# Windowed attention on one core: units of one head from each of four row bands, and the first expert's weights prepared earlier

## The chip, the cores and the metric

The kernel runs on one core of a Trainium2 chip. The metric is device time in microseconds (us) of that core; three runs of the kernel before took 1263.97 to 1266.13 us, with a median of 1265.67. A profile of one execution stands beside them.

## What is computed

`x` has 4096 tokens of 256 floats. `xn = layernorm(x)`; the result is `x + attention(xn) + experts(xn)`, all in float32. The attention part, cut to what matters (16 heads of 16, window 64):

```python
Q, K, V = heads(xn @ wq), heads(xn @ wk), heads(xn @ wv)
# per block of 64 queries: the 64 keys before it and its own 64 keys
mask = (j > i) & (j <= i + 64) & (block > 0 or j >= 64)      # i in 0..63, j in 0..127
p = softmax(where(mask, Qb @ Kw.T / 4, -inf))
local = p @ Vw
remote = softmax(masked(GQ @ GK.T / 4)) @ GV @ r_out_w         # 8 heads, 64 pooled latents
out = (sigmoid(Q.gate_l) * local + sigmoid(Q.gate_r) * remote) @ w_out
```

The experts are eight gated feed-forward layers of width 1024: expert 0 takes every token, and each token goes to one more, the best of experts 1 to 7.

## The kernel before

Three blocks follow one another. The first normalizes the tokens, transposes them, computes router logits and runs attention with the routing beside it (to 592.7 us in the profile). The second runs experts 1 to 7 over 38 tiles of 128 gathered tokens, the third expert 0 over all tokens. Engines wait for one another through semaphores that the program names.

Attention is a hand-written software pipeline over **steps** k = 0 to 165 (`steps`, L261), each engine's program written out step by step. A query tile has 128 queries; a **super tile** has four of them, 512 queries (`NS` = 8). A tile has five units (`unit`, L211): four **plain units** of four heads each and one **latent unit** (number -1), so a super tile has 20 steps. For unit k:

- PE computes the scores in step k (L577 to L594). A plain unit goes in two halves of two heads, one 32-row band of `qt` and `kt`/`ka` each: 128 queries against 192 keys (`KW`), two heads per PSUM bank in one of the banks 0 to 2, which rotate. `s_rd` counts halves that DVE has read.
- DVE takes the scores with the mask into `sub` and their maximum into `mx` (L905), in step k.
- ACT computes the exponentials into `prob` with their sums (L1028), in step k.
- DVE makes the factor `fs` of sum and gate (L932, L934) in step k+1; POOL scales `prob` by it (`scale`, L428, L436).
- PE transposes `prob` in step k+3, six transposes into banks 4 and 5 (L608 to L612); ACT copies bank 4 to `pt1` (L1003), DVE bank 5 to `pt2` (L915).
- PE multiplies by the values in step k+4: four matmuls with `v3` (L679) and two with `vp` (L682), 128 columns each, into 32-row groups of bank 6.

The 192 keys of a tile are its own 128 and 64 of the tile before. POOL's `keys` (L418) brings them into `ka` and the head of `kt`; SP's `values` (L302) copies half tiles of `v3` into `vp` by DMA. A latent unit has four transposes (L605) and four matmuls with `gvp` into four row groups of bank 7 (L664).

Between these stand, once per tile, three tail operations of PE (L623, L628, L634) with their evictions on DVE (L880, L876, L871) and ACT, and on the steps 2 to 19 of a super tile one half of a projection of the next super tile (`piece`, L232; `project`, L521, into bank 3), evicted by ACT or DVE. The last super tile has no projections. In the first 12 steps DVE also computes the routing.

When POOL has scaled the last unit, it loads and prepares the weights of the first expert (L463 to L478): they are cast to fp32r (`w13h`, `w2h`) and the rest of the split is subtracted out (`w13l`, `w2l`). All engines meet at the end of the block; the second block begins after that.

Of the kernel before, what the change touches and what calls it, by code (L numbers as in the profile page):

```python
# [13 lines left out]
P = 128  # L14
D = 256
# [21 lines left out]
def moe_block(nc, x, wq, wk, wv, wgq, wgk, wgv, r_out, gate_l, gate_r, w_out, wr_t, w1_t, w3_t, w2_t, out):  # L37
# [7 lines left out]
    with ExitStack() as ctx:  # L45
# [24 lines left out]
        with ExitStack() as over:  # L70
# [15 lines left out]
            prob1, prob2 = [o(f"prob{j}", [P, 4, KW]) for j in (1, 2)]  # L86
            remg = o("remg", [P, D])
            assert used + 2 * KD * NW + 8 * SW + 4 * (W + SW) + 8 * KW + D <= 2 * wn
# [3 lines left out]
        with ExitStack() as over:  # L92
# [12 lines left out]
            proj_ps proj_a proj_d prev_k win_k gate_e s_ps s_rd p_exp f_mul f_rdy p_sc rt_rd pt_ps pt_a pt_d pv  # L105
# [27 lines left out]
        with att:  # L133
# [22 lines left out]
            mask = sa("mask", [P, 2, 2, KW])  # L156
# [5 lines left out]
            ka = sa("ka", [P, 2, 2, SUP, KW])  # L162
            gqt = sa("gqt", [P, 2, SW])
            v3 = sa("v3", [P, 2 * SUP, H // 2, 3, HD])
            vp = sa("vp", [P, 2 * SUP, H // 2, 2 * HD])
# [4 lines left out]
            units = wraw[:].rearrange("p k n -> p (k n)").rearrange("p (j c k) -> p j c k", j=3, c=4)  # L170
            sub = [units[:, j] for j in range(2)]
            prob = [units[:, 2], prob1[:], prob2[:], sa("prob3", [P, 4, KW])[:]]
# [3 lines left out]
            pt2 = [sa(f"pt2_{j}", [P, 256]) for j in range(2)]  # L176
# [29 lines left out]
            HV = 9  # L206
# [7 lines left out]

            def halves(k):

                return k // UN * HV + (0, 2, 3, 5, 7)[k % UN], (1 if k % UN == 1 else 2)

            def plain(k):

                return k - (k + UN - 2) // UN
# [61 lines left out]
            with blk as block:  # L283
                @block.sync
                def _(sp):
# [16 lines left out]
                    def values(n):  # L302
# [28 lines left out]
                    for k in range(12, NT * UN + 1):  # L331
# [5 lines left out]
                        if r_ == 0 and 0 < s_ < NS and SUP * s_ + 3 < NT - 1:  # L337
                            values(SUP * s_ + 3)
# [7 lines left out]
                def _(g):  # L346
# [16 lines left out]
                    G.memset(vp[:].rearrange("p a g v -> p (a g v)"), 0.0)  # L363
# [5 lines left out]
                    G.memset(mask[:], 0.0)  # L369
# [10 lines left out]
                    late = mask[:, :, 1, :]  # L380
                    ch.link(G.affine_select(out=late, in_=late, compare_op=ALU.is_gt, fill=NEG, base=0,
                                            pattern=[[0, 2], [1, KW]], channel_multiplier=-1))
                    ch.link(G.affine_select(out=late, in_=late, compare_op=ALU.is_ge, fill=NEG, base=W,
                                            pattern=[[0, 2], [-1, KW]], channel_multiplier=1))

# [80 lines left out]
                    for a_, w_ in enumerate((w1v, w3v)):  # L466
                        G.dma_start(first13[:, :, a_, :], w_[0]).then_inc(m["stage0"], 16)
# [972 lines left out]
```

## Time and profile before

| | |
|---|---|
| median of 3 runs | 1265.67 us |
| the profiled execution | 1265.27 us, its span 1263.5 us (1.8 us lie around it) |
| busy in the span | PE 1194.1 us (95%), DVE 682.9 (54%), ACT 586.9 (46%), POOL 511.7 (40%) |
| granted TensorE clock, mean | 0.977 of full speed |
| first scores of attention | 72.36 us |
| last addition of attention into acc | 592.29 us, 0.42 long |
| first instruction of the second block on POOL | 624.12 us |

The page also cuts the span into 40 slices: PE is at 9 tenths or more in nearly all, except the start and one slice near 600 us (1 tenth), where POOL is busy and no other engine is.

PE records a float32 matmul as two records; x counts in the rows below are records. Matmuls are pipelined, so an engine's time for a group is best read from the start of the group to the start of the next.

### The profile page before, as it was taken

The numbers are of one execution on the slowest core, as the hardware profiler recorded it, in microseconds if no ns is written. First come the engines' busy times: TensorE is split into PE (matmuls) and PEld (weight loads), VectorE is DVE, ScalarE is ACT, GpSimd is POOL, SyncE is SP. The second block draws the span as 40 slices with busy tenths as digits, with TensorE's granted clock in tenths as the row PEclk, the third lists the DMA queues.
The fourth block names the chain that finished last, engine by engine and source line by source line (L and its number), as shares of the span: only waits on it lengthen the run. The fifth ranks groups of instructions, "written<-read, shape, count | busy, mean of one in ns | idle before, by whom it ended". The sixth has DMA issues, their size and how long they took to land. (4 is left out here: it accounts for less than half of the span.)

```text
span 1263.5 us, 25837 instructions
## 1 busy us (share of the span) xinstructions
PE 1194.1 (95%) x8452; PEld 985.1 (78%) x8453; DVE 682.9 (54%) x2302; ACT 586.9 (46%) x1751; POOL 511.7 (40%) x388
## 2 busy tenths in 40 slices
PE   5998999999999999997199999999999899999998
PEld 5966777777777777775188898898888788888887
DVE  6578777777777777674033333333334344444444
ACT  3355777686877777785022222222222233333332
POOL 7033787545454545455560550633632111111110
PEclk9978999999999999999599999999999999999999
DMA  8560323000000000001232303223220111111110
GB/s 250 200 178 7 84 90 85 14 10 2 10 2 10 2 10 2 16 2 67 97 118 93 125 29 129 75 78 129 88 69 17 42 51 51 50 50 50 50 33 17
DMA packets 81221, 78.37 MB, mean 62 GB/s; under 512 B 37744, under 2 KB 70640, under 8 KB 80880
## 3 DMA queue, kind: packets, MB, share of 16 engines
q1 hardware_dynamic: 67312, 39.54, 10.9%
q0 software_dynamic: 9600, 33.56, 7.7%
q10 hardware_dynamic: 4224, 4.19, 1.0%
q8 instruction: 46, 0.75, 0.3%
q14 instruction: 39, 0.32, 0.1%
HBM read 48.51 MB, written 26.74 MB: 60 GB/s over the span
## 5 line engine op out<-in xcount | busy, mean ns | idle before, releaser
L436 POOL TENSOR_TENSOR prob<-prob,fs 128x768 f32<-128x768 f32 (+1 forms) x120 | 165.9, 1382 | 168.5 <-DVE fs L934 137.7
L905 DVE CUSTOM_DVE_ANT_0 wraw<-bank,mask 128x192 f32<-128x192 f32 x512 | 152.8, 354 | 92.0 <-PE bank L592 89.8
L1028 ACT ACTIVATE prob<-wraw,mx 128x192 f32<-128x192 f32 x384 | 170.0, 449 | 3.5 <-DVE mx L905 2.8
L1184 PE MATMUL bank<-weights,fxh 128*128 x608 | 168.0, 398 | 1.3 <-DVE fxl L1236 1.2
L1340 PE MATMUL bank<-exh,weights 128*128 128x512 f32 x512 | 159.1, 392 | 2.8 <-PEq L1072 2.8
L1003 ACT COPY xts<-bank 128x512 f32<-128x512 f32 x160 | 93.7, 586 | 124.8 <-PE bank L612 111.6
L1184 PEld LDWEIGHTS bank<-weights,fxh 128*128 128x128 f32 x608 | 112.4, 190 | 23.3 <-issue 1.9
L1322 POOL DMA_INDIRECT gat<-yg_rows,slot x32 | 30.4, 949 | 242.8 <-DVE acc L1402 203.0
L1241 DVE TENSOR_TENSOR hs<-sl,bank 128x512 f32<-128x512 f32 x76 | 52.3, 688 | 136.7 <-ACT sl L1108 136.6
L1203 PE MATMUL bank<-weights,hth 128*128 x608 | 112.1, 285 | 2.2 <-DVE htl L1248 2.2
L1340 PEld LDWEIGHTS bank<-exh,weights 128*128 128x128 f32 x512 | 96.3, 189 | 22.8 <-issue 3.0
L1108 ACT ACTIVATE sl<-bank 128x512 f32<-128x512 f32 x76 | 45.5, 599 | 146.4 <-PE bank L1184 146.4
L1340 PE MATMUL bank<-exl,weights 128*128 128x512 f32 x256 | 100.3, 392 | 0.0
L1374 ACT ACTIVATE esl<-bank 128x512 f32<-128x512 f32 x64 | 38.3, 598 | 132.8 <-PE bank L1340 132.8
L1203 PEld LDWEIGHTS bank<-weights,hth 128*128 128x128 f32 x608 | 92.8, 188 | 2.5 <-issue 2.4
L1184 PE MATMUL bank<-weights,fxl 128*128 x304 | 94.3, 392 | 0.0
L1113 ACT CAST hth<-bank 128x512 fp32r<-128x512 f32 x76 | 40.9, 591 | 114.8 <-PE bank L1192 114.8
L1355 PE MATMUL bank<-weights,ehh 128*128 128x256 f32 x512 | 92.4, 283 | 0.0
L1203 PE MATMUL bank<-weights,htl 128*128 x304 | 85.2, 280 | 0.0
L592 PE MATMUL bank<-ka,qt 32*128 32x192 f32 x512 | 80.1, 379 | 1.7 <-DVE wraw L900 1.0
L679 PE MATMUL bank<-xts,v 128*32 128x128 f32 x1024 | 81.6, 281 | 0.0
L1355 PEld LDWEIGHTS bank<-weights,ehh 128*128 128x128 f32 x512 | 80.4, 192 | 0.6
(236 smaller groups left out, 2764.6 us busy)
## 6 DMA issues: line engine op xcount, KB each, us to landing
st<-in_w_t POOLq DMA_DIRECT2D x21, 1024.0 KB, 8.0
xg_rows<-zrow SPq DMA_DIRECT2D x1, 4864.0 KB, 17.1
xin<-xg_rows SPq DMA_DIRECT2D x38, 128.0 KB, 2.0
yg_rows<-ysb SPq DMA_DIRECT2D x38, 128.0 KB, 1.7
acc<-in_x SPq DMA_DIRECT2D x8, 512.0 KB, 5.2
xn_rows<-xn_t ACTq DMA_DIRECT2D x8, 512.0 KB, 3.7
xn_cols<-xnt SPq DMA_DIRECT2D x1, 4096.0 KB, 11.9
xn_t<-xn_rows SPq DMA_DIRECT2D x32, 128.0 KB, 2.1
```

The costliest lines, as they stand in the source:

```text
L436: G.tensor_tensor(pv_, pv_, f_.rearrange("p (h o) -> p h o", o=1).broadcast_to([P, h_, n_]), ALU.mult).then_inc(m["p_sc"], 1)
L592: last_ = T.matmul(dst[:, KW * o:KW * o + KW], qt[32 * j:32 * j + 32, b, o, g2, P * i:P * i + P], keys, start=True, stop=True)
L679: T.matmul(dst[q], v3[:, i, 2 * u + q, o:o + 2, :].rearrange("p c d -> p (c d)"), pt1[n % 2][:, P * (2 * q + o):P * (2 * q + o) + P], star ...
L905: ins = V.tensor_tensor_reduce(sub[k % 2][:, c, :], bank[(h + q) % 3][:, KW * o:KW * o + KW], mask[:, 0 if (it is None and t == 0) else 1, ...
L1003: A.copy(pt1[n % 2], bank[4][:]).then_inc(m["pt_a"], 1)
L1028: ins = A.activation(prob[k % 4][:, c, :], sub[k % 2][:, c, :], ACT.Exp, scale=-1.0, bias=mx[k % 2][:, c:c + 1], accum_out=sm[k % 4][:, c: ...
L1108: A.activation(sl[:, q, :], bank[2 * q][:], ACT.Silu).then_inc(m["silu"], 1)
L1184: last_ = T.matmul(bank[2 * q + ab][:], st_[:, k, :], wt[:, bass.ds(par, 1), k, ab, 512 * q:512 * q + 512].rearrange("p o f -> p (o f)"), ...
L1203: last_ = T.matmul(bank[6][:, 0:D], st_[:, P * c:P * c + P], wt[:, bass.ds(par, 1), c, :].rearrange("p o n -> p (o n)"), start=(n == 0), s ...
L1241: V.tensor_tensor(hs[:, 512 * q:512 * q + 512], sl[:, q, :], bank[2 * q + 1][:], ALU.mult).then_inc(m["h_sb"], 1)
L1340: last_ = T.matmul(bank[2 * (c % 2) + ab][:], wt[:, B0, k, ab, P * c:P * c + P], xs[:, k, :], start=(n == 0), stop=(n == 3 * KD - 1))
L1355: last_ = T.matmul(bank[4 + t][:, 0:D], hs_[:, c, P * t:P * t + P], wt[:, B0, c, :], start=(c == 0 and i_ == 0), stop=(c == FT - 1 and i_ ...
```

## The change

A plain unit becomes one head from each of the four row bands. Each block of 64 queries gets its own 128 keys, as in the reference: the scores are eight matmuls (four bands, two column halves of 64 queries) into the banks 0 to 3, one bank per band, and each of the four heads has 128 columns instead of 192. The values come in two matmuls of 64 query columns per head, from `vs` (the half tile before and the first half) and `v3`. `ka`, `vp`, `pt2` and `win_k` are gone, projections go to bank 5. The scores no longer rotate over banks: PE waits for the maxima of the unit before. POOL prepares expert 1's weights inside the last super tile, in pieces of 1024 columns between the scalings.

```diff
-            units = wraw[:].rearrange("p k n -> p (k n)").rearrange("p (j c k) -> p j c k", j=3, c=4)
+            units = wraw[:].rearrange("p k n -> p (k n)")[:, 0:16 * P].rearrange("p (j c k) -> p j c k", j=4, c=4)
...
-                        src, to = v3[W:P, n % (2 * SUP)], vp[:, (n + 1) % (2 * SUP)]
-                        sp.dma_start(to[0:W, :, 0:HD], src[:, :, 0, :]).then_inc(prev_v[n % 4], 16)
-                        sp.dma_start(to[W:P, :, HD:], src[:, :, 2, :]).then_inc(prev_v[n % 4], 16)
+                        here, nxt = n % (2 * SUP), (n + 1) % (2 * SUP)
+                        sp.dma_start(vs[W:P, here], v3[0:W, here]).then_inc(prev_v[n % 4], 16)
+                        sp.dma_start(vs[0:W, nxt], v3[W:P, here]).then_inc(prev_v[n % 4], 16)
...
-                        G.tensor_copy(ka[:, b, :, :, 0:P], kt[:, b, :, W:].rearrange("p g (i k) -> p g i k", i=SUP))
-                        if s_:
-                            G.tensor_copy(kt[:, b, :, 0:W], kt[:, 1 - b, :, SW:]).then_inc(m["win_k"], 1)
-                            g.wait_ge(m["win_k"], s_)
-                        G.tensor_copy(ka[:, b, :, :, P:], kt[:, b, :, 0:SW].rearrange("p g (i k) -> p g i k", i=SUP)[:, :, :, 0:W]).then_inc(m["prev_k"], 1)
+                        G.tensor_copy(kt[:, b, :, 0:W], kt[:, 1 - b, :, SW:]).then_inc(m["prev_k"], 1)
...
+                    F0 = NU * (NS - 1) + 1
+                    def first(j):
+                        if j == 0:
...
+                            for a_, w_ in enumerate((w1v, w3v)):
+                                G.dma_start(first13[:, :, a_, :], w_[0]).then_inc(m["stage0"], 16)
+                        if j == 9:
+                            g.wait_ge(m["st_done"], 4)
+                            G.dma_start(first2[:], w2v[0]).then_inc(m["stage0"], 16)
+                        if 5 <= j < 13:
+                            k_, a_, lo = (j - 5) // 4, (j - 5) // 2 % 2, (j - 5) % 2
+                            hi_ = w13h[:, 0, k_, a_, :]
+                            if lo:
+                                g.wait_ge(m["st_done"], j - 5)
+                                G.tensor_tensor(w13l[:, 0, k_, a_, :], first13[:, k_, a_, :], hi_.bitcast(F32), ALU.subtract).then_inc(m["st_done"], 1)
+                            else:
+                                g.wait_ge(m["stage0"], 32)
+                                G.tensor_copy(hi_, first13[:, k_, a_, :]).then_inc(m["st_done"], 1)
+                        if 14 <= j < 18:
...
                     for k in range(1, NT * UN + 1):
                         scale(k - 1)
+                        if F0 <= k < F0 + 18:
+                            first(k - F0)
...
-                                await_(pe, m["s_rd"], it, 8 * HV, h + q - 2)
-                                dst = bank[(h + q) % 3]
-                                    g2, j = u // 2, 2 * (u % 2) + q
-                                    for o in range(2):
-                                        keys = ka[32 * j:32 * j + 32, b, g2, i, :] if o == 0 else kt[32 * j:32 * j + 32, b, g2, P * i:P * i + KW]
-                                        last_ = T.matmul(dst[:, KW * o:KW * o + KW], qt[32 * j:32 * j + 32, b, o, g2, P * i:P * i + P],
-                                                         keys, start=True, stop=True)
+                            if k:
+                                pe.wait_ge(m["s_rd"], 2 * k)
+                                g2, o = u // 2, u % 2
+                                for w_ in range(2):
+                                    c0 = P * i + W * w_
+                                    for j in range(4):
+                                        last_ = T.matmul(bank[j][W * w_:W * w_ + W, 0:P], qt[32 * j:32 * j + 32, b, o, g2, c0:c0 + W],
+                                                         kt[32 * j:32 * j + 32, b, g2, c0:c0 + P], start=True, stop=True)
...
-                            last_ = project(p, bank[3], (part,))
+                            last_ = project(p, bank[5], (part,))
...
-                                for o in range(2):
-                                    for q in range(2):
-                                        T.matmul(dst[q], v3[:, i, 2 * u + q, o:o + 2, :].rearrange("p c d -> p (c d)"),
-                                                 pt1[n % 2][:, P * (2 * q + o):P * (2 * q + o) + P], start=(o == 0), stop=False)
-                                for q in range(2):
-                                    last_ = T.matmul(dst[q], vp[:, i, 2 * u + q, :], pt2[n % 2][:, P * q:P * q + P], start=False, stop=True)
+                                g2, o = u // 2, u % 2
+                                for w_, v_ in enumerate((vs, v3)):
+                                    for j in range(4):
+                                        last_ = T.matmul(bank[6][32 * j:32 * j + 32, P * g2 + W * w_:P * g2 + W * w_ + W],
+                                                         v_[:, i, 4 * g2 + j, o:o + 2, :].rearrange("p c d -> p (c d)"),
+                                                         pt1[n % 2][:, P * j + W * w_:P * j + W * w_ + W], start=(o == 0 and w_ == 0), stop=(o == 1 and w_ == 1))
...
-                                    for o in range(2):
-                                        c = 2 * q + o
-                                        ins = V.tensor_tensor_reduce(sub[k % 2][:, c, :], bank[(h + q) % 3][:, KW * o:KW * o + KW],
-                                                                     mask[:, 0 if (it is None and t == 0) else 1, o, :], -HD ** -0.5, 3.0e38,
-                                                                     ALU.add, ALU.min, mx[k % 2][:, c:c + 1])
-                                    ins.then_inc(m["s_rd"], 1)
-                            V.tensor_copy(pt2[n % 2][:], bank[5][:, 0:256]).then_inc(m["pt_d"], 1)
+                                for c in range(4):
+                                    ins = V.tensor_tensor_reduce(sub[k % 2][:, c, :], bank[c][:, 0:P], mask[:, 0 if t == 0 else 1, :],
+                                                                 -HD ** -0.5, 3.0e38, ALU.add, ALU.min, mx[k % 2][:, c:c + 1])
+                                    if c % 2:
+                                        ins.then_inc(m["s_rd"], 1)
```

On PE, a step of the first super tile before: the values of one unit, the scores of another, the transposes of a third (bank is PSUM, xts holds pt1, wraw and prob the units' probabilities; q_... are the semaphores waited for).

```order
L679 MATMUL bank<-xts,v 32x128 [waits q_pt_d,q_pt_a]
L679 MATMUL bank<-xts,v 32x128 x3
L682 MATMUL bank<-pt_1,vp 32x128 x2
L592 MATMUL bank<-ka,qt 128x192 [waits q_s_rd]
L592 MATMUL bank<-kt,qt 128x192
L592 MATMUL bank<-ka,qt 128x192 [waits q_s_rd]
L592 MATMUL bank<-kt,qt 128x192
L610 MATMUL bank<-ident,prob 128x128 [waits q_pt_d,q_pt_a,q_p_sc]
L611 MATMUL bank<-ident,prob 128x128
L612 MATMUL bank<-ident,prob 128x128
```

The last three rows stand there once more. Now, at the same place:

```order
L677 MATMUL bank<-xts,vs 32x64 [waits q_pt_a]
L677 MATMUL bank<-xts,vs 32x64 x3
L677 MATMUL bank<-xts,v 32x64 x4
L600 MATMUL bank<-kt,qt 64x128 [waits q_s_rd]
L600 MATMUL bank<-kt,qt 64x128 x7
L611 MATMUL bank<-ident,prob 128x128 [waits q_pt_a,q_p_sc]
L611 MATMUL bank<-ident,prob 128x128 x3
```

Eight smaller matmuls each for values and scores, four transposes for six, and one wait for the whole unit's scores where there were two for halves.

On POOL in the last super tile, from the first piece of the weights on, with the change (before, only scalings stand here):

```order
L459 CAST weights<-first 128x1024
L422 TENSOR_TENSOR prob<-prob,fs 128x512
L456 TENSOR_TENSOR weights<-first,weights 128x1024
L422 TENSOR_TENSOR wraw<-wraw,fs 128x512
L459 CAST weights<-first 128x1024
L422 TENSOR_TENSOR wraw<-wraw,fs 128x512
L456 TENSOR_TENSOR weights<-first,weights 128x1024
L422 TENSOR_TENSOR prob<-prob,fs 128x512
L450 DMA first<-in_w_t 128x8x256
L459 CAST weights<-first 128x1024
L422 TENSOR_TENSOR prob<-prob,fs 128x512
L456 TENSOR_TENSOR weights<-first,weights 128x1024
```

Casts and subtractions that stood behind the last scaling now alternate with the scalings of the last super tile.

## Rows read from the trace of the kernel before

**Rows 1.** Stretches: us; busy of PE, PEld, DVE, ACT, POOL; clock; DMA share, GB/s.

```profile
310.67:374.51 63.84, 63.59 (x567) 47.09 (x564) 45.74 (x211) 47.86 (x175) 31.88 (x25) 1.00 0.05 6
...
533.08:572.84 39.76, 39.76 (x385) 28.74 (x382) 31.34 (x156) 32.38 (x121) 20.73 (x15) 1.00 0.01 2
74.40:115.00 40.60, 34.22 (x202) 24.29 (x201) 36.90 (x136) 21.12 (x77) 15.24 (x13) 0.75 0.46 141
...
80.00:90.00 10.00, 9.57 (x36) 6.74 (x37) 9.59 (x37) 4.89 (x19) 3.05 (x3) 0.50 1.04 348
```

**Rows 2.** Waits, 200 to 500 us: total us, times, longest.

```profile
ACT xts L1003 <- PE bank L612: 65.5, 60, 2.2
```

**Rows 3.** PE in order of time, 310 to 322 us: start, us, what, idle before.

```profile
310.32 0.43 PE L664 MATMUL bank<-xts,gvp 128*32 128x128 f32 x8
310.67 0.39 PE L584 MATMUL bank<-lmask,ident_b 128*128 128x512 bf16 x1
...
316.49 0.63 PE L679 MATMUL bank<-xts,v 128*32 128x128 f32 x8
...
317.27 0.60 PE L592 MATMUL bank<-ka,qt 32*128 32x192 f32 x4
...
318.13 0.33 PE L610 MATMUL bank<-ident,prob 128*128 128x128 f32 x1
...
318.84 0.38 PE L628 MATMUL bank<-ident,mix 128*128 128x128 f32 x2
...
321.19 0.66 PE L605 MATMUL bank<-ident,prob 128*128 128x128 f32 x4
321.68 1.03 PE L634 MATMUL bank<-ow,mixt 128*128 128x256 f32 x4
```

**Rows 4.** DVE and ACT in order of time, 315 to 322 us.

```profile
318.33 0.36 DVE L905 CUSTOM_DVE_ANT_0 wraw<-bank,mask 128x192 f32<-128x192 f32 x1 [0.62 <-PE bank L592]
318.62 0.08 DVE L905 DVE_READ_ACCUMULATOR2_ANT mx<- 128x1 f32 x1
...
319.45 0.42 DVE L915 COPY pt<-bank 128x256 f32<-128x256 f32 x1
...
319.10 0.59 ACT L1003 COPY xts<-bank 128x512 f32<-128x512 f32 x1 [0.93 <-PE bank L612]
319.58 0.38 ACT L1016 COPY remg<-bank 128x256 f32<-128x256 f32 x1
```

**Rows 5.** PE in order of time, 61 to 62.5 us.

```profile
61.55 0.56 PE L544 MATMUL bank<-pool_t,wraw 128*128 128x64 f32 x4
61.94 0.66 PE L546 MATMUL bank<-wraw,pool_t 128*128 128x128 f32 x4
```

**Rows 6.** POOL in order of time, 578 to 625 us.

```profile
578.96 1.04 POOL L436 TENSOR_TENSOR wraw<-wraw,fs 128x512 f32<-128x512 f32 x1 [1.19 <-DVE fs L930]
...
595.39 3.59 POOL L469 CAST weights<-first 128x4096 fp32r<-128x4096 f32 x1 [6.56 <-DMA first<-in_w_t]
599.07 8.80 POOL L471 TENSOR_TENSOR weights<-first,weights 128x4096 fp32r<-128x4096 f32 x1
...
614.29 1.89 POOL L475 CAST weights<-first 128x2048 fp32r<-128x2048 f32 x1 [5.22 <-DMA first<-in_w_t]
616.26 4.49 POOL L477 TENSOR_TENSOR weights<-first,weights 128x2048 fp32r<-128x2048 f32 x1
624.12 0.09 POOL L1135 MEMSET gtick<- 1x1 f32 x1 [3.37 <-POOLq L283]
```

**Rows 7.** DVE in order of time, the end of attention.

```profile
592.29 0.42 DVE L871 TENSOR_TENSOR acc<-bank,acc 128x256 f32<-128x256 f32 x1 [1.22 <-PE bank L634]
```

**Rows 8.** PE in order of time: six transposes near 80 us; a pause at 328 us.

```profile
79.76 0.47 PE L610 MATMUL bank<-ident,wraw 128*128 128x128 f32 x1
...
80.95 0.78 PE L518 MATMUL bank<-xh,wh 128*128 128x512 f32 x1
...
328.37 0.40 PE L518 MATMUL bank<-wh,xh 128*128 128x288 f32 x1 [0.25 <-ACT gsg L990]
```

More of the change, by code:

```diff
@@ L213, in unit @@
                 return k // UN, (0, -1, 1, 2, 3)[k % UN]
[L215 to L221, printed above, removed]
             def tail(k, r):
@@ L336, in _ @@
                             values(SUP * (s_ + 1) + (r_ - 14) // 2)
-                        if r_ == 0 and 0 < s_ < NS and SUP * s_ + 3 < NT - 1:
+                        if r_ == 0 and 0 < s_ < NS:
                             values(SUP * s_ + 3)
@@ L439, in _ @@
                     split(0)
-                    keys(0)
                     g.wait_ge(m["xt_act"], NS)
@@ L448, in scatter @@
                             G.indirect_dma_start(xg_rows, bass.IndirectOffsetOnAxis(slot[:, t:t + 1], 0), tl[t % 4], None).then_inc(sc_out[t % 4], 16)
+                    w1v, w3v, w2v = by_rows(w1_t), by_rows(w3_t), by_rows(w2_t)
+                    F0 = NU * (NS - 1) + 1
+                    def first(j):
+                        if j == 0:
+                            g.wait_ge(m["proj_ps"], NPC * NS)
+                            g.wait_ge(m["s_ps"], NU * (NS - 1))
+                            g.wait_ge(m["xt_out"], 16)
+                            for q in range(4):
+                                g.wait_ge(sc_out[q], 16 * (NT // 4))
+                            for a_, w_ in enumerate((w1v, w3v)):
[13 more added lines that the diff above has]
+                        if 14 <= j < 18:
+                            c_, lo = 4 * ((j - 14) // 2), (j - 14) % 2
+                            hi_ = w2h[:, 0, c_:c_ + 4, :]
+                            if lo:
+                                g.wait_ge(m["st_done"], j - 6)
+                                G.tensor_tensor(w2l[:, 0, c_:c_ + 4, :], first2[:, c_:c_ + 4, :], hi_.bitcast(F32), ALU.subtract).then_inc(
+                                    m["st_done" if j < 17 else "w_split"], 1)
+                            else:
+                                g.wait_ge(m["stage0"], 48)
+                                G.tensor_copy(hi_, first2[:, c_:c_ + 4, :]).then_inc(m["st_done"], 1)
@@ L596, in step @@
                         n = k - LT
                         if 0 <= n < NT * UN:
-                            u = unit(n)[1]
                             pe.wait_ge(m["p_sc"], n + 1)
@@ L666, in step @@
                             else:
-                                pe.wait_ge(m["pt_d"], plain(n) + 1)
                                 if u == 0:
@@ L910, in step @@
-                        n = k - LT
-                        if 0 <= n < NT * UN and unit(n)[1] >= 0:
-                            if n > 1:
-                                v.wait_ge(m["pv"], n - 1)
-                            v.wait_ge(m["pt_ps"], n + 1)
-                            V.tensor_copy(pt2[n % 2][:], bank[5][:, 0:256]).then_inc(m["pt_d"], 1)
+                            if k > 1:
+                                v.wait_ge(m["p_exp"], k - 1)
+                            v.wait_ge(m["s_ps"], k + 1)
@@ L1019, in step @@
                             u = unit(k)[1]
[L1020 to L1029 removed]
+                            if u < 0:
+                                a.wait_ge(m["s_rd"], 2 * k + 2)
+                                ins = A.activation(prob[k % 4].rearrange("p a b -> p (a b)"), sub[k % 2].rearrange("p a b -> p (a b)"),
+                                                   ACT.Exp, scale=HD ** -0.5)
+                            else:
+                                for c in range(4):
+                                    if c % 2 == 0:
+                                        a.wait_ge(m["s_rd"], 2 * k + c // 2 + 1)
+                                    ins = A.activation(prob[k % 4][:, c, :], sub[k % 2][:, c, :], ACT.Exp, scale=-1.0, bias=mx[k % 2][:, c:c + 1],
+                                                       accum_out=sm[k % 4][:, c:c + 1])
                             ins.then_inc(m["p_exp"], 1)
```

135 lines of the change are left out of this document (46 added, 89 removed).

## The prediction

> **What bounds the kernel now.** I read the stretches first, then the waits, then TensorE's order of time. The attention loop starts at 72 us and ends with the last addition to acc at 592.71 us [rows 7]. In a steady super tile (four query tiles, 63.84 us) PE is busy 63.59 us, ACT 47.86, DVE 45.74, POOL 31.88 [rows 1]; in the last super tile, which has no projections, three tiles take 39.76 us, 13.25 each, with PE busy throughout [rows 1]. The waits agree: between 200 and 500 us ACT waits 65.5 us for L612's transposes, that is for PE [rows 2]. So PE's own work is the time of attention, but for the first 12 steps (74.4 to 115 us), where DVE computes the routing and is busy 36.90 of 40.60 us [rows 1]. After attention PE is idle for 32 us while POOL alone prepares expert 1's weights [rows 1, 6]. The experts (624 to 1263.5 us) are not touched by the change.
>
> **One plain unit on PE, before.** It reads as differences of starts [rows 3]: values times weights 317.27 - 316.49 = 0.78 us, scores 318.13 - 317.27 = 0.86, six transposes 318.84 - 318.13 = 0.71. Together 2.35.
>
> **One plain unit, after.** Four transposes take 321.68 - 321.19 = 0.49 (L605) [rows 3]; so two more cost 0.22, 0.11 for a record of 128 columns, 0.86 ns a column.
>
> Scores: today two row bands run side by side (eight records of 192 columns, 0.16 each, would take 1.3 us one by one, and the group takes 0.86), each with four records in turn. That leaves 0.86 - 4 x 0.16 = 0.22 for filling and the switch to the next group. The change gives eight places (four bands by two column halves) with two records of 128 columns each, 0.11 apiece: 2 x 0.11 + 0.22 = 0.44 if all eight run side by side. If the two halves of a band take turns it is 0.66, if still only two run at once 1.10. No row has bands and column groups at once; the nearest is L664, where all four column groups do run together (eight records of 128 columns in 310.67 - 310.32 = 0.35 us) [rows 3]. I take 0.44 and keep 0.66 for the range.
>
> Values: four column groups with four records of 64 columns each. L664's 0.35 is 2 x 0.11 + 0.13. If a record shrinks with its columns (0.055), it is 4 x 0.055 + 0.13 = 0.35; if it keeps a floor, the only short records of the trace, L544 with 64 columns, stand (61.94 - 61.55)/4 = 0.10 apart [rows 5], and it is 0.13 + 4 x 0.10 = 0.53. L544 loads 128 columns of weights for each record, the new form 32, so I take 0.38, near the low end.
>
> The Trainium skill ("TensorEngine Tiling (Array Packing)", Instruction Overhead) speaks against cutting 128 columns into two of 64: each matmul carries some 60 cycles of overhead, and a dimension that is already small should not be divided. By that rule the values would cost about 0.1 us more per unit, an estimate from that page, or some 13 us in all.
>
> Sum: 0.44 + 0.49 + 0.38 = 1.31 instead of 2.35, **1.04 us less per unit**, 16.6 per super tile of 16 such units. PE alone would need 63.59 - 16.6 = 47.0. With the slow ends (0.66 and 0.53, 1.68) the unit saves 0.67, the super tile 10.7.
>
> **The others, and the new wait.** ACT: its copies of 512 and 256 columns take 0.59 and 0.38 [rows 4], 0.82 ns a column; 64 columns fewer per exponential save 0.053, for 64 heads 3.4: ACT needs 47.86 - 3.4 = 44.5. DVE: a masked maximum repeats every 318.62 - 318.33 = 0.28 for 192 columns [rows 4], about 0.21 for 128 (1.04 ns a column, 0.08 fixed, if the columns' share is the 0.20 that the accumulator's 0.08 leaves); 64 x 0.07 = 4.5, and the copies of pt2 (0.42 x 16 = 6.7) vanish: 34.5. POOL's scaling falls as 128x768 becomes 128x512, and it is far from the bound. Small copies of keys vanish, the V copies move to whole rows; both lie beside PE's work with steps to spare.
>
> Scores get one set of banks (0 to 3) where three rotated. PE may write the scores of unit k+1 only when DVE has read all of unit k; behind that wait stand the transposes of k-2 and everything later on PE. The loop: scores begin to first maximum was 318.33 - 317.27 = 1.06 [rows 3, 4], less the 0.42 by which the scores shrink, 0.64; four maxima 0.92; a handover of about 0.1. That is 1.65 per step, against an average step of 47.0/20 = 2.35, so it binds only in steps with little other PE work. But PE (47.0) and ACT (44.5) are now near each other and both uneven: PE steps run from 1.3 (no projection) to about 3, ACT's from 1.2 (latent unit) to about 3 (a query projection to evict), and PE waits for ACT's copies and evictions. Adding up the larger of the two step by step gives about 52. Between 47.0 and 52 I take 50.8: **13 us saved in each of the six steady super tiles, 78 us**.
>
> **First super tile.** The 12 routing steps save DVE's share only, nine plain units with 4 x 0.07 + 0.42 = 0.7: 6.3. The other eight steps save 13 x 8/20 = 5. I take 9, since not all of DVE's share lies on the path.
>
> **Last super tile.** Its steps take 13.25/5 = 2.65 now. POOL gets the weights: casts and subtractions that took 3.59, 8.80, 1.89 and 4.49 us [rows 6] come in 12 pieces, 18.8 us, one after a scaling each, plus 13 scalings of 1.04 [rows 6] and the handovers: about 34 us over 13 steps, 2.6 a step, so there PE and ACT wait for POOL and little is won. The seven other steps win about 0.6 each, 4 in all. I take 3, for the clock's sake (below). The transfers are issued five steps, some 12 us, ahead; today POOL waits 6.56 and 5.22 us for them [rows 6].
>
> **The gap.** Between acc's last addition and POOL's first instruction of the next block lie 624.12 - 592.71 = 31.4 us [rows 6, 7]. POOL's subtraction ends at 616.26 + 4.49 = 620.75, so 3.4 of it is the passage from block to block and stays; **28 us** go, if POOL is done before attention is, which the sum above allows with about two steps to spare. The new block starts with a paused PE either way.
>
> Sum: 78 + 9 + 3 + 28 = 118. The profiled execution took 1265.27 us (0.4 below the median of the three runs, 1265.67): 1265.3 - 118 = **1147 us**.
>
> **Rivals.**
> (a) *The two halves of a band take turns, and short records have a floor* (1.68 per unit). PE needs 52.9 per super tile, with some waits about 56: 8 x 6 + 6 + 2 + 28 = 84 saved, **1181**. For it: no row shows both kinds of tile at once. Against: L664 and L592 show each kind running together. 0.17.
> (b) *Waits hardly cost anything*: PE's 47.5 is reached: 16.3 x 6 + 12 + 5 + 28 = 143, **1122**. For it: three units lie between transposes and scores. Against: PE and ACT are level, and one set of banks couples them tightly. 0.13.
> (c) *Slower than before: the clock.* PE's granted clock was 0.50 from 80 to 90 us although PE was busy 9.57 of 10 us there [rows 1]. It is 1.00 in all steady stretches, where PE never pauses. After the change PE pauses in most steps. At the low level the same six transposes took 1.19 us (79.76 to 80.95 [rows 8]) instead of 0.71, a factor of 1.7. If all attention ran so, a super tile would need 47 x 1.7 = 80, 16 more than now: 6 x 16 + 20 - 28 = 88 more, **1353**. Between 50.8 and 80 the loss is about 29 per super tile, 204 over seven; 118 of that, 58% of the attention loop, is the point from which it is slower. Against: pauses of 0.25 us at 328 us left the clock alone [rows 8], and the expected pauses are a few tenths. 0.04 for slower, and 0.10 for a part of it (a few microseconds at the low level in each super tile, **1160 to 1195**).
> (d) *The weights are not ready when attention ends*, or POOL's pieces hold PE longer than I think: the last super tile grows by up to 10, **1157**. Inside the forecast's own range.
> (e) *The change does nothing because PE was not the limit*: 28 for the gap remains, **1237**. The 63.59 of 63.84 speaks against it. 0.01.
>
> **How the numbers follow.** Forecast with (d) 0.55, (a) 0.17, (b) 0.13, partial (c) 0.10, (c) 0.04, (e) 0.01. The time is the forecast's, 1147; its own range is 1130 to 1165. For 8 in 10 I go to 1118 below, which holds (b), and to 1192 above, which holds (a) and most of partial (c). A measurement of this kernel tells about 0.2%, 2.5 us, from no change: faster 0.95, slower 0.04, and 0.01 for a partial (c) that eats the whole gain.
>
> **What would show it.** Steady super tiles near 51 us, with PE busy below 95% and ACT at 44; scores 0.44 from first record to the transposes, values 0.38; the waits of PE for DVE's maxima and for ACT as the new entries; POOL's last w2 piece ending before acc's last addition; the pause between blocks near 4 us. Wrong would be: scores of 0.66 or more (a), a granted clock below 1.00 between 140 and 500 us (c), or a last super tile longer than 62 us (d).

## The result, and the profile after

The changed kernel takes 1143.47 us (median of 4 runs, 1142.10 to 1145.64) against 1265.03 before (1263.97 to 1266.13): a ratio of 0.9041, 95% interval 0.9023 to 0.9058. The profiled execution took 1145.64 us, with a span of 1143.9.

The difference of the two profiled spans, cut at four marks (first latent scores of tile 4, first latent scores of tile 28, the end of acc's last addition, POOL's first instruction of the next block), in us:

| stretch | before | after | saved | predicted |
|---|---|---|---|---|
| start to tile 4 (first super tile) | 148.64 | 136.71 | 11.9 | 9 |
| tile 4 to 28 (six super tiles) | 384.44 | 304.27 | 80.2 | 78 |
| tile 28 to the last addition | 59.63 | 59.73 | -0.1 | 3 |
| last addition to the next block | 31.41 | 0.54 | 30.9 | 28 |
| experts | 639.38 | 642.65 | -3.3 | 0 |
| span | 1263.5 | 1143.9 | 119.6 | 118 |

The stretches after (PE, PEld, DVE, ACT, POOL busy, granted clock, DMA): two steady super tiles, the last one (from 2.6 us ahead of tile 28's first latent scores on), and the gap; [rows 1] has such stretches of before.

```profile
266.41:316.93 50.52, 47.41 (x726) 32.23 (x723) 35.77 (x195) 43.88 (x174) 23.50 (x23) 1.00 0.08 18
316.93:367.18 50.25, 47.44 (x727) 32.24 (x724) 35.74 (x195) 43.88 (x174) 23.48 (x23) 1.00 0.07 18
438.40:500.71 62.31, 50.95 (x764) 31.37 (x763) 43.19 (x197) 43.93 (x176) 44.78 (x37) 0.84 0.18 60
500.71:501.25 0.54, 0.00 (x0) 0.00 (x0) 0.01 (x1) 0.00 (x0) 0.00 (x1) 0.50 0.00 0
```

In a steady super tile PE is busy 47.4 of 50.3 us, 94%; before it was 63.59 of 63.84 [rows 1]. In the last one the mean clock is 0.84 and POOL has twice its usual work.

One plain unit on PE, in order of time; [rows 3] is the same of before:

```profile
282.87 0.32 PE L677 MATMUL bank<-xts,vs 128*32 128x64 f32 x8
283.01 0.29 PE L677 MATMUL bank<-xts,v 128*32 128x64 f32 x8
283.23 0.47 PE L600 MATMUL bank<-kt,qt 32*64 32x128 f32 x16
283.64 0.66 PE L611 MATMUL bank<-ident,wraw 128*128 128x128 f32 x4
284.13 0.38 PE L627 MATMUL bank<-ident,mix 128*128 128x128 f32 x2
```

From start to start: values 0.36 us (0.78 before), scores 0.41 (0.86), transposes 0.49 (0.71). Sixteen score records of 0.11 each, as the transposes showed, would take 1.76 us one by one, and 0.44 for the records alone if the eight places of the array ran as two halves in turn; in 0.41 all eight run side by side.

PE's waits in four steady super tiles (216 to 417 us; engine, line waited for, us in total, times, longest); before, in a longer stretch, ACT waited for PE [rows 2]:

```profile
PEld bank L600 <- DVE wraw L892: 6.5, 12, 1.0
PEld bank L526 <- ACT gsg L974: 5.9, 12, 0.7
PEld bank L591 <- DVE mx L896: 4.1, 14, 0.5
PEld bank L526 <- ACT qt L967: 3.8, 4, 1.0
PE bank L600 <- DVE wraw L892: 3.7, 6, 0.9
PE bank L526 <- ACT qt L967: 2.9, 4, 0.7
PE bank L526 <- ACT gsg L974: 2.2, 8, 0.5
```

A weight load (PEld) and the matmul behind it wait for the same thing, so the two rows of a line overlap and must not be added up. PE's own idle time is 11.6 us in these four super tiles, and its own rows hold nearly all of it. Two new waits stand out: 3.7 us behind a latent unit, whose scores fill bank 0 until DVE has subtracted the maxima (L892), and 5.1 us (2.9 + 2.2) for ACT's evictions of the projections from bank 5. One of the first kind, on PE and on PEld, with the latent scores ahead of it:

```profile
266.41 0.39 PE L591 MATMUL bank<-lmask,ident_b 128*128 128x512 bf16 x1
269.31 0.48 PE L600 MATMUL bank<-kt,qt 32*64 32x128 f32 x16 [0.16 <-DVE wraw L892]
269.31 0.24 PEld L600 LDWEIGHTS bank<-kt,qt 32*64 32x64 f32 x16 [0.32 <-DVE wraw L892]
```

POOL in the last super tile, in order of time: scalings (L422) with a cast (L459) or a subtraction (L456) after each, then the end of the preparation and the next block:

```profile
461.34 1.03 POOL L459 CAST weights<-first 128x1024 fp32r<-128x1024 f32 x1
462.34 1.03 POOL L422 TENSOR_TENSOR wraw<-wraw,fs 128x512 f32<-128x512 f32 x1
463.34 2.35 POOL L456 TENSOR_TENSOR weights<-first,weights 128x1024 fp32r<-128x1024 f32 x1
465.65 1.03 POOL L422 TENSOR_TENSOR prob<-prob,fs 128x512 f32<-128x512 f32 x1
...
488.55 2.36 POOL L465 TENSOR_TENSOR weights<-first,weights 128x1024 fp32r<-128x1024 f32 x1
...
491.86 1.05 POOL L422 TENSOR_TENSOR wraw<-wraw,fs 128x512 f32<-128x512 f32 x1
501.25 0.09 POOL L1119 MEMSET gtick<- 1x1 f32 x1 [8.34 <-POOLq L272]
```

From 457 us on POOL hardly pauses until 492.9, and PE waits for its scalings. DVE is held too. Its product of `sm` and the gate for the factor (L916, four columns, 0.16 us as a median) took 3.65 and 2.36 us at two places, and both times ended together with one of POOL's pieces. DVE, then POOL:

```profile
470.27 3.65 DVE L916 TENSOR_TENSOR fs<-sm,gsg 128x4 f32<-128x4 f32 x1
475.22 2.36 DVE L916 TENSOR_TENSOR fs<-sm,gsg 128x4 f32<-128x4 f32 x1
```

```profile
469.57 2.36 POOL L456 TENSOR_TENSOR weights<-first,weights 128x1024 fp32r<-128x1024 f32 x1
471.88 1.04 POOL L422 TENSOR_TENSOR wraw<-wraw,fs 128x512 f32<-128x512 f32 x1
472.87 1.03 POOL L459 CAST weights<-first 128x1024 fp32r<-128x1024 f32 x1
...
475.21 2.35 POOL L456 TENSOR_TENSOR weights<-first,weights 128x1024 fp32r<-128x1024 f32 x1
```

The 17 products from tile 28 on took 11.4 us together; with the preparation behind the loop (the first experiment below) they took 2.6. The stretches of two us show the clock:

```profile
464.00:466.00 2.00, 0.92 (x33) 0.51 (x32) 1.81 (x5) 1.58 (x5) 2.00 (x2) 1.00 0.03 8
466.00:468.00 2.00, 1.26 (x11) 0.80 (x14) 1.71 (x11) 0.52 (x2) 2.00 (x3) 0.89 0.00 0
468.00:470.00 2.00, 1.54 (x34) 0.97 (x35) 1.00 (x6) 1.62 (x9) 2.00 (x3) 0.50 0.70 174
...
478.00:480.00 2.00, 1.74 (x15) 0.88 (x14) 1.24 (x11) 1.49 (x6) 1.56 (x2) 1.00 0.00 0
...
490.00:492.00 2.00, 0.03 (x1) 0.03 (x1) 1.11 (x2) 0.02 (x1) 2.00 (x3) 0.86 0.00 0
```

PE was busy 0.92 and 1.26 of 2 us from 464 to 468, and the clock then fell to 0.50 until shortly before 478; after PE's wait of 2.25 us for POOL, up to 492 us, it was 0.50 again into the next block, to 508.

### The profile page after: what moved, and what is told of

Same layout as the page of the kernel before. It is cut to its first block and busy times, and to the rows that moved or that the text cites. A ratio compares the mean times of both kernels' runs of the same rounds, so it can differ in the third digit from the quotient of the medians.

```text
span 1143.9 us, 28077 instructions
## 1 busy us (share of the span) xinstructions
PE 1073.4 (94%) x9732; PEld 870.6 (76%) x9733; DVE 610.2 (53%) x2174; ACT 556.3 (49%) x1751; POOL 446.0 (39%) x382
## 5 line engine op out<-in xcount | busy, mean ns | idle before, releaser
L896 DVE CUSTOM_DVE_ANT_0 wraw<-bank,mask 128x128 f32<-128x128 f32 x512 | 118.6, 287 | 43.5 <-PE bank L600 21.6
L422 POOL TENSOR_TENSOR prob<-prob,fs 128x512 f32<-128x512 f32 x80 | 83.5, 1044 | 86.8 <-DVE fs L918 75.3
L422 POOL TENSOR_TENSOR wraw<-wraw,fs 128x512 f32<-128x512 f32 x80 | 83.4, 1043 | 87.1 <-DVE fs L918 73.4
L1012 ACT ACTIVATE wraw<-wraw,mx 128x128 f32<-128x128 f32 x256 | 99.9, 399 | 6.5 <-DVE mx L896 6.5
L1012 ACT ACTIVATE prob<-wraw,mx 128x128 f32<-128x128 f32 x256 | 99.8, 397 | 2.5 <-DVE mx L896 2.4
## 6 DMA issues: line engine op xcount, KB each, us to landing
xn_cols<-xnt SPq DMA_DIRECT2D x1, 4096.0 KB, 11.9
```

Source lines behind the costliest of these rows:

```text
L422: G.tensor_tensor(pv_, pv_, f_.rearrange("p (h o) -> p h o", o=1).broadcast_to([P, h_, n_]), ALU.mult).then_inc(m["p_sc"], 1)
L896: ins = V.tensor_tensor_reduce(sub[k % 2][:, c, :], bank[c][:, 0:P], mask[:, 0 if t == 0 else 1, :], -HD ** -0.5, 3.0e38, ALU.add, ALU.min ...
L1012: ins = A.activation(prob[k % 4][:, c, :], sub[k % 2][:, c, :], ACT.Exp, scale=-1.0, bias=mx[k % 2][:, c:c + 1], accum_out=sm[k % 4][:, c: ...
```

## The experiments

**Where did the last super tile's gain go?** Expert 1's preparation back behind the loop, in the same pieces:

```diff
-                        if F0 <= k < F0 + 18:
-                            first(k - F0)
...
+                    for j in range(18):
+                        first(j)
                     g.wait_ge(m["w_split"], 1)
```

> The changed kernel, with expert 1's weights prepared in the same 12 pieces, but all behind the attention loop instead of inside the last super tile. Theory (POOL's pieces between the scalings, and the low clock that PE's waits for them bring, cost the last super tile about 10 us): tiles 28 to 31 start 10.7 us apart, the last addition to acc comes about 17 us after tile 31's start, near 490 us instead of 500.7, the clock stays 1.00 up to there, a gap of about 31 us returns, and the time is 1161 to 1166. Rival (the last super tile is slow whatever POOL does, because its pipeline runs empty): the last addition stays at 499 to 501 and the time is 1172 to 1177.

1160.66 us (1159.00 to 1162.77; ratio 0.9167, 0.9148 to 0.9186). Tiles 28 to 31 start 10.6 us apart, and from tile 28 to the last addition it takes 48.97 us instead of 59.73, with the clock at 1.00:

```profile
440.31:489.28 48.97, 41.79 (x716) 26.11 (x716) 32.93 (x187) 40.77 (x165) 23.41 (x23) 1.00 0.12 37
```

So the pieces cost 10.8 us there, stalls and clock together: the theory holds. POOL in order of time, its last piece and the next block:

```profile
511.47 2.34 POOL L465 TENSOR_TENSOR weights<-first,weights 128x1024 fp32r<-128x1024 f32 x1
517.18 0.09 POOL L1119 MEMSET gtick<- 1x1 f32 x1 [3.38 <-POOLq L272]
```

The next block begins at 517.18, 15.9 us later than with the change. Moving the preparation won 27.9 - 0.5 us of gap and gave back 10.8.

**The same part alone, in the kernel before** (the helper first() of the change, called after each scaling):

```diff
                     for k in range(1, NT * UN + 1):
                         scale(k - 1)
+                        if F0 <= k < F0 + 18:
+                            first(k - F0)
```

> The kernel before, with only the preparation of expert 1's weights moved into its last super tile, in the changed kernel's pieces and steps. Theory (POOL's rate is what counts there: scaling 1.47 plus a cast of 1.04 or a subtraction of 2.36, on average 3.2 us a step against the 2.65 that a step takes): the last super tile grows by 5 to 8 us, the gap of 31.4 shrinks to below 1, and the time is 1239 to 1243. Rival (in slower steps the pieces are hidden): the last super tile keeps its 59.6 us and the time is 1233 to 1236.

1241.73 us (1240.53 to 1242.96) against 1266.83, ratio 0.9799 (0.9782 to 0.9817). From tile 28 to the last addition 66.77 us instead of 59.63, 7.1 more, as the theory said. This part alone wins 25 us where steps take 2.65 us; with the faster steps it wins 17 (1160.66 - 1143.47). Of the 8 us between, 3.7 are the greater loss in the last super tile (10.8 against 7.1): there the two parts of the change compete for POOL's time. Another 3.5 are only the shorter gap that is to be won (27.9 against 31.4).

**Less for POOL: DVE takes the subtractions.** POOL keeps the casts; DVE subtracts at the end of the next step.

```diff
+                        j = k - F0 - 1
+                        if j in LOW:
+                            n = LOW.index(j)
+                            v.wait_ge(m["c_done"], n + 1)
...
+                            V.tensor_tensor(lo_, all_, hi_.bitcast(F32), ALU.subtract).then_inc(m["st_done" if n < 5 else "w_split"], 1)
```

> The changed kernel, with the six subtractions of the weights on DVE, one step after POOL's cast of the same piece; POOL keeps the casts. Theory (POOL's pieces hold the last super tile): POOL falls from 37 to about 23 us between 455 and 493 us, tile 31 starts near 474 instead of 479.0, the last addition to acc comes near 491, and the time is 1131 to 1136. Rival (not POOL but the emptying pipeline): 1141 to 1146. Rival (DVE becomes the bound, 1.2 to 2 us more in six steps): 1137 to 1141.

1140.41 us (1139.91 to 1142.59; ratio 0.9000, 0.8985 to 0.9015): in the range of the third case, but by luck. The next block begins at 501.18 instead of 501.25, so attention won nothing; the 3.0 us by which the profiled execution is faster lie in the experts (639.6 instead of 642.65), which the edit doesn't touch. Tile 31 starts at 478.15, hardly earlier, although the clock stays 1.00 until 486. POOL and then DVE in order of time:

```profile
456.99 1.95 POOL L424 TENSOR_TENSOR prob<-prob,fs 128x512 f32<-128x512 f32 x1 [0.21 <-DVE fs L903]
...
472.54 1.04 POOL L424 TENSOR_TENSOR wraw<-wraw,fs 128x512 f32<-128x512 f32 x1
```

```profile
456.82 1.21 DVE L923 TENSOR_TENSOR weights<-first,weights 128x1024 fp32r<-128x1024 f32 x1
...
472.61 2.05 DVE L923 TENSOR_TENSOR weights<-first,weights 128x1024 fp32r<-128x1024 f32 x1 [0.73 <-POOL weights L454]
```

Whichever starts second waits for the other: POOL's scaling takes 1.95 instead of 1.04 behind a subtraction of DVE, DVE's subtraction 2.05 instead of 1.21 behind a scaling. DVE's wait for the cast holds its next maxima besides.

**The same work dealt out evenly** (subtractions of w1 and w3 in halves, one piece a step; w2's subtractions behind the last scaling):

```diff
+                        if 5 <= j < 17:
+                            n, q = (j - 5) // 3, (j - 5) % 3
...
+                                c_ = slice(FF // 2 * (q - 1), FF // 2 * q)
+                                G.tensor_tensor(lo_[:, c_], all_[:, c_], hi_[:, c_].bitcast(F32), ALU.subtract).then_inc(m["st_done"], 1)
...
+                    for j in (19, 20):
+                        first(j)
```

> The changed kernel, with expert 1's preparation dealt out evenly: the subtractions of w1 and w3 cut in half (12 pieces of about 1.1 us, one a step, instead of 1.04 and 2.36 in turn), w2's two casts in the two steps behind them, its two subtractions (4.7 us) behind the last scaling. Theory (POOL's rate between 455 and 493 us holds the last super tile): tile 31 starts at 473 to 475 instead of 479.0, the last addition comes at 490 to 492, POOL ends near 492, block 2 begins 3.4 behind that, near 495, against 501.25, and the time is 1135 to 1139. Rival (pieces on POOL cost their sum wherever they stand): 1141 to 1146.

1135.98 us (1135.49 to 1139.25; ratio 0.8986, 0.8969 to 0.9002), as the theory said but for the last addition, which ends at 493.19: tile 31 starts at 474.47, POOL ends at 492.0, the next block begins at 495.37, 5.9 us earlier than the changed kernel's 501.25. The order of POOL's pieces counts, not their sum alone: POOL is done only 0.9 us earlier, but its last scaling ends at 487.4 instead of 492.9. Two things changed at once, the halves and the place of w2's subtractions (4.7 us, now behind that scaling); which of them gave how much is open. From tile 28's first latent scores to tile 31's it takes 33.9 us here and in the two later kernels with these pieces, with the clock at 1.00, against 36.7 to 38.5 in the seven kernels with the pieces of the change, where the clock fell on the way.

**Do the eight places of the scores hinder each other?**

```diff
-                                for w_ in range(2):
-                                    c0 = P * i + W * w_
-                                    for j in range(4):
+                                for j in range(4):
+                                    for w_ in range(2):
+                                        c0 = P * i + W * w_
```

> The changed kernel, with the scores' eight matmuls issued band by band, the two column halves of one band one behind the other, instead of four bands for one half and then four for the other. Theory (eight places that do not disturb each other): scores still take 0.40 us from the first record to the transposes, the super tile stays at 50.2 to 50.5 and the time within 3 us of 1143.5. Rival (the two halves of a band take turns, and only the order hid it): scores take about 0.66, up to 0.25 x 16 = 4 us more per super tile, and the time is 1160 to 1175.

1143.42 us (1142.43 to 1146.98); scores 0.41 us (281.94 to 282.35). Rival (a)'s turns show in neither order.

**What does a short record cost?** Values in records of 32 columns:

```diff
-                                        last_ = T.matmul(bank[6][32 * j:32 * j + 32, P * g2 + W * w_:P * g2 + W * w_ + W],
...
+                                        for c_ in (W * w_, W * w_ + 32):
+                                            last_ = T.matmul(bank[6][32 * j:32 * j + 32, P * g2 + c_:P * g2 + c_ + 32],
...
```

> The changed kernel, with each values matmul of 64 columns cut into two of 32 (32 records of 32 columns per plain unit instead of 16 of 64). Theory (a record of float32 costs its columns, 0.056 us for 64 in each of the four column groups): the values stay at 0.36 us per unit, the super tile within 1 us of 50.3, the time 1141 to 1147. Rival (a floor of some 0.05 us for a record, which the 64 columns just meet): the values take 0.36 + 4 x 0.056 = 0.58, up to 3.5 us more per super tile, time 1155 to 1172. By the Trainium skill's rule of some 60 cycles a matmul (TensorEngine Tiling (Array Packing), Instruction Overhead), an estimate from that page, the cost would lie in between or above.

1145.79 us (1141.28 to 1146.07), steady super tile 50.76. PE in order of time:

```profile
283.43 0.34 PE L678 MATMUL bank<-xts,vs 128*32 128x32 f32 x15
283.57 0.20 PE L678 MATMUL bank<-xts,v 128*32 128x32 f32 x1
283.58 0.20 PE L678 MATMUL bank<-xts,vs 128*32 128x32 f32 x1
283.59 0.33 PE L678 MATMUL bank<-xts,v 128*32 128x32 f32 x15
283.85 0.47 PE L600 MATMUL bank<-kt,qt 32*64 32x128 f32 x16
```

The values take 0.42 us (283.85 - 283.43), 0.06 more than with 64 columns, where columns alone would give 0.36 and the floor 0.58. It lies between, nearer the columns: at 32 a small price per record shows. At 64 hardly any does: 16 such records take 0.36, and L664's eight of 128 columns took 0.35 [rows 3].

**Is PE's wait at the latent unit the price of one set of score banks?** First only the order of PE in the step behind it, then also the three bands whose banks are free:

```diff
+                        for part_ in ((turns, scores) if k % UN == 2 and k > UN else (scores, turns)):
+                            part_()
```

> The changed kernel, with PE's order turned in one step of five: in the step behind a latent unit the transposes (0.41 to 0.49 us) go ahead of the scores, which wait there for DVE's subtraction (L892). Theory (that wait, 10.2 us in the four super tiles from 216 to 417 us, is the price of the single set of score banks, and it lies on the path): the steady super tile falls by 1 to 1.6 us from 50.3, the time by 7 to 12, to 1131 to 1137. Rival (PE's wait only mirrors the pace of ACT, busy 43.9 of 50.3, so that work moved into it only makes ACT and DVE late): super tile 49.9 to 50.8, time 1140 to 1147.

> As the run with the transposes first, and in the same steps the scores of three row bands (banks 1 to 3, which the latent unit does not use) go ahead of the wait, so that only the fourth band, in bank 0, stands behind it; and a latent unit waits for the reading of bank 0 alone (first two maxima). Theory (the wait is on the path): 1.8 to 2.6 us less per super tile, 14 to 20 in all, time 1124 to 1130. Rival (ACT sets the pace): 1138 to 1146.

1144.50 (1142.64 to 1146.93) and 1139.45 us (1135.99 to 1142.71). The next block begins at 501.72 and 501.29, as before these edits (501.25), so attention did not get shorter. The profiled execution of the second is 2.9 us faster than the changed kernel's, all of it in the experts (639.6 instead of 642.65), which the edit doesn't touch. A steady super tile of the second:

```profile
341.80:392.44 50.64, 48.14 (x726) 32.29 (x722) 35.92 (x197) 44.09 (x174) 23.52 (x23) 1.00 0.07 18
```

50.64 instead of 50.25. The wait for L892, 0.9 us per super tile, is gone from the list of waits. Instead PE waits 1.3 us once per super tile ahead of transposes that now come earlier (its own row names ACT's copy, that of the weight load POOL's scaling), and PE is busy 0.7 us longer. So these orders trade one wait for another, and the gain that the theory promised did not come.

**Then ACT?** Its evictions ahead of the exponentials (the call of take_piece moved up in ACT's step), and, in another kernel, less work for it (PA without the first query, the casts of columns on POOL):

```diff
-            PA = (2, 4, 5, 6, 7, 8)
+            PA = (4, 5, 6, 7, 8)
...
-                            A.copy(xh[:, 0, :], xnt[:, 0, W + (s_ + 2) * SW:W + (s_ + 3) * SW]).then_inc(m["x_hi"], 1)
```

> The changed kernel, with ACT's evictions of a projection (query, gates' query, values) moved ahead of the step's exponentials instead of behind them. The runs with the transposes first showed that PE's wait for DVE at the latent unit is not on the path; the next waits of PE in the steady super tiles are for ACT's evictions of bank 5 (gsg L974 8.1 us, qt L967 6.7 us in four super tiles). Theory A (bank 5 being free late is what holds PE): 2 to 3.5 us less per super tile, time 1118 to 1131. Theory B (ACT works without a pause through the steps with evictions, so their order gives nothing; ACT's load there sets the pace): super tile 49.5 to 50.8, time 1137 to 1147.

> The changed kernel, with work taken from ACT: the two casts of normalized columns (L1017, L1020, 0.62 us each) go to POOL, and the eviction of the first query projection (two of 0.6 us) goes to DVE, which has the same of the second; ACT falls from 43.9 to about 41.4 us per super tile, DVE rises from 35.7 to 36.9. Theory B (ACT's load in the steps with projections sets the pace there): 1 to 2.4 us less per super tile, time 1125 to 1137. Theory A (the lateness of the eviction, not ACT's sum): 0.3 to 1 less, 1136 to 1142. Rival C (PE alone sets the pace, its records being pipelined more loosely than 47.4 of 50.3 says): no change, 1141 to 1146.

1140.16 us (1138.50 to 1143.66; ratio 0.9009, 0.8983 to 0.9036, which overlaps the changed kernel's) and 1146.64 (1144.51 to 1146.88). The next block of the first begins at 499.14, 2.1 us earlier than the changed kernel's. A steady super tile of the one and of the other:

```profile
338.93:388.86 49.93, 47.19 (x723) 32.23 (x724) 35.63 (x195) 43.85 (x175) 23.48 (x23) 1.00 0.08 18
```

```profile
344.56:395.43 50.87, 47.61 (x723) 32.22 (x724) 37.56 (x197) 42.48 (x171) 24.65 (x25) 1.00 0.07 18
```

With the evictions first PE's wait of 5.1 us for them is gone, but its wait behind the latent units grows from 3.7 to 5.3 us and a new one of 2.9 for ACT's copies of the transposes appears (PE's own rows, 200 to 400 us). 0.3 us are won instead of 2 to 3.5: theory A falls. With ACT 1.4 us lighter (2.4 were meant) and DVE 1.8 us heavier the super tile is 0.6 longer. PE's wait for ACT's eviction of a query is gone (2.9), but the engines that took the work hold PE in its place: 2.3 us for DVE's product with the gates (L880) and 1.7 for POOL's split of the columns (L408), which PE did not wait for in this stretch before. So nothing was won, but this does not show that ACT's load is without weight: theory B is left open.

**Together.** Evictions first, lighter ACT and even pieces; then without the lighter ACT:

> The changed kernel with the evictions first, the lighter ACT and expert 1's preparation spread evenly, together. If A or B holds: the spread's 7.5 us and 8 to 20 us from the steady super tiles add up, 1115 to 1128. If C holds: the spread alone remains, 1134 to 1138.

> The changed kernel with the two edits that made it faster alone: ACT's evictions ahead of the exponentials (steady super tile 49.9 instead of 50.3) and expert 1's preparation spread evenly with its last two subtractions behind the last scaling. If they do not disturb each other, 3 and 7.5 us add up: 1131 to 1135, and the last super tile ends some 52 us after tile 28's start. If the two compete (an eviction ahead of the exponentials makes POOL's scalings later, which is where the pieces need room): 1135 to 1139.

1140.49 us (1138.45 to 1144.61), a miss: its tile 28 starts at 442.24, 3.7 us later than without the lighter ACT (438.58). That kernel takes 1136.74 (1134.62 to 1138.12; ratio 0.8971, 0.8959 to 0.8983), in the range of the second case, but not for its reason: its next block begins at 493.40, 7.8 us earlier than the changed kernel's; alone the two edits gave 5.9 and 2.1, so in attention they add up. The experts took 643.0 us of its profiled span and 638.9 of that with the even pieces alone: the times of these two can't be told apart. Both beat the changed kernel.

## Why the prediction held, and which of its steps failed

- **What bounds** (PE before, then PE with waits): right. PE is busy 94%, ACT 43.9 us (forecast 44.5), DVE 35.7 (34.5; the 0.28 that this forecast begins with is 0.29 by its own difference, which changes little).
- **The plain unit:** scores 0.41 (0.44 forecast), transposes 0.49 (0.49), values 0.36 (0.38), together 1.26 instead of 1.31. Rival (a) is out.
- **The Trainium skill's rule** against cutting 128 columns into two of 64, some 60 cycles a matmul: 0.36 us for 16 records shows none of the 0.1 us estimated from "TensorEngine Tiling (Array Packing)", Instruction Overhead, and the measurement decides. At 32 columns a price begins, 0.06 us a unit; there the trace agrees with the direction of that rule.
- **The steady super tile:** 50.7 against 50.8 as the mean of six. That PE also waits for ACT's evictions was right, 1.3 us of the 2.9 that PE idles in a super tile. The step that failed is the loop of the score banks: it was worked out for plain units alone, 1.65 us, binding "only in steps with little other PE work". Waits for plain maxima (L896) cost PE 0.3 us a super tile. What costs more, 0.9, is the latent unit, whose loop the sum did not have: from its first scores to the next scores it takes 2.9 us (266.41 to 269.31). That the waits add up to the size forecast is partly luck. It stays open why taking one wait away brings others of about its size: without the latent unit's the super tile was 0.4 us longer, without that for ACT's evictions 0.3 shorter, and with the lighter ACT 0.6 longer; the first two at once were not tried. A second set of columns in the same four banks was not tried, since PE would write a bank that DVE is reading; by the Trainium skill ("PSUM — Partial Sum Buffer", PSUM bank collisions raise a hardware error) that raises an error, and no run here shows it.
- **First super tile:** mis-sized, 11.9 instead of 9. The two parts of its sum, 6.3 and 5, were near; the 2.3 taken off them had no row behind it.
- **Last super tile:** the failed term. "One after a scaling each ... about 34 us over 13 steps" came true (455.77 to 490.91, 35.1 us), but not "the seven other steps win about 0.6 each": nothing was won, -0.1 instead of 3. The pieces cost 10.8 us there. The sum counted POOL's own time and the waits for it; POOL also held DVE's products for the factors, 11.4 us instead of 2.6. And PE's waits brought the clock down to 0.50 twice, for which the forecast had taken off 1 us. How the 10.8 divide among these was not separated. This is rival (c) in one stretch, from 467 to 478 us and again from 491; I had looked for it in the steady part, where the clock stayed 1.00.
- **The gap:** 30.9 instead of 28. I kept 3.4 us as a passage that stays. It runs from POOL's own last piece (3.37 before [rows 6], 3.38 with the preparation behind the loop, 3.37 with the even pieces). In the changed kernel POOL is done 7.8 us before the last addition, so the passage runs beside PE's end, and 0.54 remains.
- **The experts:** 3.3 us longer in the profiled execution, unchanged in code. Around the passage from the routed experts to expert 0 the mean clock over 100 us was 0.98 before and 0.95 after, which is about that much. In the other kernels' profiles the experts take 638.8 to 643.0 us, nearly all with the change in them, so nothing shows it to be an effect of the change.

The errors, +2, +3, -3, +3 and -3 us, nearly cancel: that the total of 118 is better than its terms is luck.

## What to carry to other kernels

Work moved into an engine's idle time is free only if every step has room for its piece: compare piece plus regular work with the length of a step as it will be after the change, deal it out in small pieces, and put what finds no room behind the last regular piece. Look at the other engines' small instructions too, which a long piece may hold. An engine that is late where PE has little work cost twice here, by the wait and by the clock that fell after it. When several waits of a fraction of a microsecond share a loop, removing one mostly showed another here; test each before believing that it is the price. And add up only the waits of one engine: a weight load and its matmul can both record the same one.

## What the runs showed of the hardware

- Four row bands by two column halves run at once: 16 records of 0.11 us in 0.41, in either order.
- POOL's scaling and DVE's subtraction of two SBUF operands exclude each other: 1.04 becomes 1.95, 1.21 becomes 2.05. A DVE product of only four columns was held as well, 3.65 us instead of 0.16 behind a subtraction, a scaling and a cast of POOL in a row. The Trainium skill ("GPSIMD Engine Reference", Specifications) names this contention for DVE instructions with two SBUF inputs; the trace agrees.
- The passage to the next block takes 3.4 us behind POOL's last piece, and 0.5 to 0.7 behind DVE's last addition where POOL has long been idle.
- The same pause can cost the clock or not: between the routed experts and expert 0 PE pauses 2.16 us in both kernels. Before, the clock stayed 1.00 behind it for another 6 us; in the changed kernel's profile it was 0.60 and 0.55 in the next 4 us.
